# One-column waiting products ahead of the attention values, and VectorE's last rotary product ahead of the refining steps

## The chip, the cores and the metric

The program runs on one core of a Trainium2 chip. The metric is the device time of one execution in microseconds. The kernel before took 2904.12 us (median of 3 runs, 2901.47 to 2907.11).

## What is computed

`x` and `ctx` are 64 sequences of 64 tokens with 128 features. A gated cross-attention is added to `x` once; then six layers follow on the normalised result, each a local attention with 16 heads of 64 and a gated feed-forward network. The changed code stands in the six layers:

```python
def attn_layer(x, Wqkv, qs, ksc, Wo):
    q, k, v = jnp.split(x @ Wqkv, 3, -1)
    q = l2norm(q) * qs
    k = l2norm(k) * ksc
    q = q * cos * scale + rotate_half(q) * sin * scale
    k = k * cos * inv + rotate_half(k) * sin * inv
    out = local_attention(q, k, v)
    return out.transpose(0, 2, 1, 3).reshape(b, n, INNER) @ Wo

for i in range(6):
    x = attn_layer(shift_tokens(x), Wqkv[i], q_scale[i], k_scale[i], Wo[i]) + x
    x = ffn_layer(shift_tokens(x), ln_g[i], ln_b[i], W1[i], b1[i], W2[i], b2[i]) + x
```

`l2norm` divides each head by its length; `local_attention` is a softmax over a window of 32 back, times the values.

## The kernel before

The 4096 tokens are cut into tiles of 128 (two sequences). Two tiles are a pair, and 16 pairs make a layer: 96 pairs over the six layers. Everything lies in on-chip memory; each engine has a program of its own, written out by hand, whose `step(k, q, L)` is called once per pair and works on several pairs at different stages. Engines wait for each other through semaphores, and the order within a step is the order of the calls. The first five (TensorE, VectorE) steps of a layer are written out, the others run in a hardware loop.

For a pair `p` and half `a`: TensorE projects into six banks (`project`, L673 to L675, three products of 512 columns); ScalarE squares the four q and k banks (L1094) and copies the values (L1103); VectorE multiplies the same banks with the rotary tables (`rotary`, L1480) and sums the squares (L1467). When all eight banks of the pair are summed, VectorE refines the inverse lengths in nine small steps on 128x64 numbers (`newton_ops`, L1513 to L1532). GpSimd adds the two rotary halves (`rotary_sum`, L444) and scales them with these inverse lengths (`scale_qk`, L453). TensorE transposes the result (L747), makes scores (L758, L764), transposes probabilities (L777) and multiplies them with the values (`values`, L795, 64 products of 64x64). The feed-forward products are L817, L824, L837 and L850; L808 is the output product.

`values` waits for up to three or four semaphores, and then calls `carry_wait`, whose product bears one of the waits. It writes one column of the bank that the values then overwrite:

```python
def carry_wait(col=0):
    mm(OT[0][:, col:col + 1], identb[:], identb[:, 0:1], start=True, stop=True)
```

The first operand behind the output is the stationary one, of 128 rows and 128 columns in bfloat16 (the identity), the second the moving one with one column. In the trace each product has two rows: LDWEIGHTS under PEld and MATMUL under PE. L536 is this product. It runs twice a pair, 192 times in all: ahead of the first half's values, where it follows the products L850, and ahead of the second half's, where it follows a projection (L675). The second waits for ScalarE's copies L1142 of the first half's result.

On VectorE the end of a step reads (lines 1673 to 1677):

```python
                rotary(k, 1, 2)
                sum_squares(k, 1, 3)
                newton_ops(k)
                rotary(k, 1, 3)
                ffn_hidden(k - 3, 0)
```

The first transposes of the pair on TensorE (L747) wait for this last rotary product (its bank is written again) and for the first scaling by GpSimd.

Of the kernel before, what the change touches and what calls it, by code (L numbers as in the profile page):

```python
# [68 lines left out]
def transformer_program(nc, x, ctx_in, wgate, bgate, outnorm, wqkv, qscale, kscale, wo, w1, w2, vec,  # L69
                        rot_c, band_c, causal_c, out):  # L70
    with ExitStack() as stack:
        def sb(name, shape, dt=F32):
            return stack.enter_context(nc.sbuf_tensor(name, shape, dt))
# [25 lines left out]
        OT = [O0, O1]  # L99
# [7 lines left out]
        identb = sb("identb", [128, 128], BF16)  # L107
# [137 lines left out]
        def g3(ap, n):  # L245

            return ap.rearrange("p (a n) -> p a n", n=n)
# [27 lines left out]
        def live(p):  # L275

            return not isinstance(p, int) or 0 <= p < PAIRS

        def ahead(p, a=0, u=0):

            return isinstance(p, int) and p == 0 and a == 0 and u < 4

        def since(eng, signal, count):

            if not isinstance(count, int) or count > 0:
                eng.wait_ge(signal, count)

        def opening(q, d):

            return isinstance(q, int) and q == d  # L290

        def local(q, d):

            return (q - d) % NQUAD if isinstance(q, int) else q - d
# [236 lines left out]
        def _(pe):  # L531
            mm = nc.tensor.matmul

            def carry_wait(col=0):

                mm(OT[0][:, col:col + 1], identb[:], identb[:, 0:1], start=True, stop=True)  # L536


            def context_transposes(u):
# [751 lines left out]
        def _(dve):  # L1291
# [168 lines left out]
            def sum_squares(p, a, u, hoisted=False):  # L1460

                if not live(p) or (ahead(p, a, u) and not hoisted):
                    return
                n, c = 2 * p + a, 4 * a + u
                dve.wait_ge(sq_done, 4 * n + u + 1)
                since(dve, newton, NEWTON * p)
                v.tensor_reduce(ss[:, 8 * c:8 * c + 8], g3(sq[:, u, :], DH), AX_X, ALU.add).then_inc(ss_red, 1)  # L1467

            def rotary(p, a, u, hoisted=False):

                if not live(p) or (ahead(p, a, u) and not hoisted):
                    return
                n, c = 2 * p + a, 4 * a + u
                dve.wait_ge(sq_done, 4 * n + u + 1)
                since(dve, add_done, 4 * n + u - 7)
                o, bk = (u % 2) * 2 * DH, UNIT[a][u]
                both = cr_ur[:, :, c, :].rearrange("p v (h n) -> p v h n", n=DH)
                twice = g3(bk[:], DH).unsqueeze(1).broadcast_to([128, 2, 8, DH])
                table = tabs[:, o:o + 2 * DH].rearrange("p (v n) -> p v n", v=2).unsqueeze(2).broadcast_to([128, 2, 8, DH])
                tt(both, twice, table, ALU.mult).then_inc(rope_done, 1)  # L1480
# [27 lines left out]
            def norm_op(p, k):  # L1508

                y, b, c = nwt[:, 0, :], nwt[:, 1, :], nwt[:, 2, :]  # L1510
                if k == 0:
                    dve.wait_ge(ss_red, 8 * p + 8)
                    op = ts(ss[:], ss[:], 1e-24, None, ALU.max)  # L1513
                else:
                    dve.wait_ge(newton, NEWTON * p + k)
                    if k == 1:
                        op = ts(y.bitcast(I32), ss[:].bitcast(I32), -0.5, MAGIC, ALU.mult, ALU.add)
                    elif k == 2:
                        op = tt(b, y, y, ALU.mult)
                    elif k == 3:  # L1520
                        op = tt(c, b, ss[:], ALU.mult)
                    elif k == 4:
                        op = stt(b, c, -10.0 / 3.0, c, ALU.add, ALU.mult)
                    elif k == 5:
                        op = stt(y, b, 5.0, y, ALU.add, ALU.mult)
                    elif k == 6:
                        op = tt(b, y, y, ALU.mult)
                    elif k == 7:
                        op = stt(c, b, -0.5 * 0.375 ** 3, ss[:], ALU.mult, ALU.mult)
                    else:  # L1530
                        since(dve, rv_done, 8 * p)
                        op = stt(rinv[:], c, 1.5 * 0.375, y, ALU.add, ALU.mult)  # L1532
                op.then_inc(newton, 1)

            def newton_ops(p):

                if live(p):
                    for k in range(NEWTON):
                        norm_op(p, k)

            def row_max(p, a):

                if not live(p):
                    return
                n = 2 * p + a
                dve.wait_ge(s_mm, n + 1)
                v.tensor_reduce(smax[:, a, :], g3(S_[:], S), AX_X, ALU.max).then_inc(s_max, 1)  # L1547

            def row_shift(p, a):

                if not live(p):
                    return
                n = 2 * p + a
                dve.wait_ge(s_max, n + 1)
                since(dve, pt_mm, n - 1)
                tt(g3(es[:, a, :], S), g3(S_[:], S), bc(smax[:, a, :], S), ALU.subtract).then_inc(s_sub, 1)  # L1556

            def row_sum(p, a):

                if not live(p):  # L1560
                    return
                n = 2 * p + a
                dve.wait_ge(e_exp, n + 1)
                v.tensor_reduce(ssum[:, a, :], g3(es[:, a, :], S), AX_X, ALU.add).then_inc(e_sum, 1)  # L1564

            def row_inverse(p, a):

                if not live(p):
                    return
                n = 2 * p + a  # L1570
                dve.wait_ge(e_sum, n + 1)
                since(dve, pn_ready, n - 1)
                v.reciprocal(sinv[:, a, :], ssum[:, a, :]).then_inc(e_inv, 1)  # L1573
# [15 lines left out]
            def ffn_scale(f):  # L1589

                if not live(f):
                    return
                dve.wait_ge(frs_done, f + 1)
                since(dve, w1_mm, 3 * f)
                tt(fxn[:], CEB[:, 0:256], frs[:], ALU.mult).then_inc(fn_step, 1)

            def ffn_hidden(f, c):

                if not live(f):
                    return  # L1600
                dve.wait_ge(gelu_done, 3 * f + c + 1)
                rows = slice(0, FCH[c])
                stt(fh[rows, c, :], UPB[c][rows, 256:512], vecs[rows, 3 + c:4 + c], fh[rows, c, :], ALU.add,
                    ALU.mult).then_inc(h_ready, 1)
# [9 lines left out]
            def new_tables_at(p, first, L):  # L1614

                if not first or isinstance(L, int):
                    return
                dve.wait_ge(rope_done, 8 * p)
                tt(tabs[:], rot_base[:], scales[:, bass.ds(L, 1), :, :].rearrange("p o a b -> p (o a b)"),
                   ALU.mult).then_inc(tabs_ready, 1)  # L1620
                dve.wait_ge(tabs_ready, L + 1)
                dve.wait_ge(w1_ready, L)
                ts(gain[:], vecs_all[:, bass.ds(L * NVEC, 1)], 1.0, None, ALU.mult).then_inc(gain_ready, 1)
# [19 lines left out]
            def step(k, q, L):  # L1643

                new_tables_at(k, opening(q, 0), L)
                rotary(k, 0, 0)
                sum_squares(k, 0, 0)
                rotary(k, 0, 1)
                sum_squares(k, 0, 1)
                ffn_hidden(k - 4, 1)  # L1650
                rotary(k, 0, 2)
                rotary(k, 0, 3)
                row_max(k - 1, 0)
                ffn_hidden(k - 4, 2)
                row_shift(k - 1, 0)
                sum_squares(k, 0, 2)
                sum_squares(k, 0, 3)
                row_sum(k - 1, 0)
                rotary(k, 1, 0)
                row_inverse(k - 1, 0)  # L1660
                row_max(k - 1, 1)
                ffn_scale(k - 3)
                row_shift(k - 1, 1)
                rotary(k, 1, 1)
                residual(k - 2, local(q, 2))
                row_sum(k - 1, 1)
                row_inverse(k - 1, 1)
                sum_squares(k, 1, 0)
                ffn_residual(k - 4, local(q, 4))
                new_vectors_at(k - 3, opening(q, 3), L)  # L1670
                sum_squares(k, 1, 1)
                sum_squares(k, 1, 2)
                rotary(k, 1, 2)
                sum_squares(k, 1, 3)
                newton_ops(k)
                rotary(k, 1, 3)
                ffn_hidden(k - 3, 0)
                end_adds_at(q, L)

            for q in range(5):  # L1680
                step(q, q, 0)
# [55 lines left out]
```

## Time and profile before

| | |
|---|---|
| median of 3 runs | 2904.12 us |
| profiled execution | 2906.13 us |
| its span (first to last instruction) | 2904.3 us |
| TensorE products (PE) | 2803.0 us, 97% |
| TensorE weight loads (PEld) | 2284.4 us, 79% |
| VectorE (DVE) | 2644.7 us, 91% |
| ScalarE (ACT) | 2307.3 us, 79% |
| GpSimd (POOL) | 2361.8 us, 81% |
| mean granted TensorE clock | 0.988 |
| chain that ended last | PE 88%; issue 4%; DVE 4%; ACT 2%; POOL 2% |

Busy time is the time in which an engine had an instruction running; weight loads overlap products. The chain is followed back from the last instruction, at each step to what released it.

### The profile page before, as it was taken

The page shows a single profiled execution, that of the slowest core. Times are in us where ns is not written, and L with a number is a line of the kernel's source. Part 1 is how long each engine was busy: PE and PEld are TensorE (multiplying, and loading weights), DVE is VectorE, ACT ScalarE, POOL GpSimd, SP SyncE. Part 2 cuts the span into 40 slices and gives each one's busy share as a digit, 9 for nine tenths or more (in the row PEclk, how much of TensorE's full clock was granted, in tenths as well). Part 3 has the DMA queues.
Part 4 walks back from the last instruction along what each step waited for, and adds up shares of the span by engine and source line. Part 5 has one row for each costly group of instructions (what it writes and reads, how often), then busy time and mean ns, then how long its engine had stood idle before and what let it go on. Part 6 is the DMA issues. An engine that isn't in the chain of part 4 may idle for free.

```text
span 2904.3 us, 106555 instructions
## 1 busy us (share of the span) xinstructions
PE 2803.0 (97%) x38735; PEld 2284.4 (79%) x38735; DVE 2644.7 (91%) x3955; ACT 2307.3 (79%) x4230; POOL 2361.8 (81%) x2207
## 2 busy tenths in 40 slices
PE   7889999999999999999999999999999999999998
PEld 3668888788888878888878888878888877888886
DVE  5589999999999999999999999989999999999995
ACT  3467888878888878888788888878888888888885
POOL 2678888888888888888888888888888888888883
PEclk8799999999999999999999999999999999999999
DMA  4000000000000000000000000000000000000001
GB/s 134 24 2 2 0 0 0 0 14 27 1 0 0 0 14 27 1 0 0 0 2 21 20 0 0 0 1 14 27 1 0 0 1 14 5 1 0 0 0 30
DMA packets 21369, 27.88 MB, mean 10 GB/s; under 512 B 4896, under 2 KB 18208, under 8 KB 20384
## 3 DMA queue, kind: packets, MB, share of 16 engines
q1 hardware_dynamic: 21152, 24.99, 2.7%
q8 instruction: 136, 2.23, 0.3%
q14 instruction: 81, 0.66, 0.1%
HBM read 22.89 MB, written 2.10 MB: 9 GB/s over the span
## 4 chain that ended last, share of the span: by engine, by line
PE 88%; issue 4%; DVE 4%; ACT 2%; POOL 2%; POOLq 0%; DVEq 0%; ACTq 0%
PE o L808 11%; PE s L764 7%; PE o L795 7%; PE o L747 6%; PE p L747 5%; PE s L777 5%; PE p L837 5%; PE p L673 5%; PE p L674 4%; PE p L675 4%; PE p L850 4%; PE s L837 3%; PE o L673 2%; PE o L674 2%; PE o L675 2%
## 5 line engine op out<-in xcount | busy, mean ns | idle before, releaser
L444 POOL TENSOR_TENSOR arena<-arena 128x512 f32<-128x512 f32 x768 | 974.8, 1286 | 56.5 <-POOL xs_lo L432 43.6
L453 POOL TENSOR_TENSOR arena<-arena,rinv 128x512 f32<-128x512 f32 x768 | 777.8, 1044 | 188.9 <-DVE rinv L1532 188.9
L1467 DVE TENSOR_REDUCE ss<-sq 128x8 f32<-128x512 f32 x768 | 498.5, 669 | 0.5 <-ACT sq L1094 0.5
L462 POOL TENSOR_TENSOR es<-es,sinv 128x1024 f32<-128x1024 f32 x192 | 365.2, 1902 | 115.3 <-DVE sinv L1573 108.0
L1122 ACT ACTIVATE es<-es 128x1024 f32<-128x1024 f32 x192 | 203.5, 1060 | 247.5 <-DVE es L1556 242.3
L808 PE MATMUL o<-oT,wo_s 128*128 128x256 f32 x1536 | 357.1, 385 | 0.0
L1480 DVE TENSOR_TENSOR arena<-p,tabs 128x1024 f32<-128x1024 f32 x288 | 350.2, 1216 | 7.1 <-ACT sq L1094 6.1
L1480 DVE TENSOR_TENSOR arena<-o,tabs 128x1024 f32<-128x1024 f32 x288 | 350.5, 1217 | 2.8 <-ACT sq L1094 2.2
L808 PEld LDWEIGHTS o<-oT,wo_s 128*128 128x128 f32 x1536 | 284.0, 190 | 41.2
L1547 DVE TENSOR_REDUCE smax<-s 128x16 f32<-128x1024 f32 x192 | 229.5, 1196 | 75.1 <-PE s L764 75.0
L673 PE MATMUL p<-w_hi,xs_hi 128*128 128x512 f32 x576 | 289.5, 503 | 1.8 <-ACT vt L1103 1.0
L1131 ACT COPY pT<-s 128x1024 f32<-128x1024 f32 x192 | 194.7, 1014 | 75.4 <-PE s L777 72.9
L747 PEld LDWEIGHTS p<-ident,arena 128*128 128x128 f32 x1536 | 192.1, 141 | 61.7 <-issue 4.1
L747 PE MATMUL p<-ident,arena 128*128 128x128 f32 x1536 | 231.6, 273 | 6.9 <-DVE arena L1480 4.2
L1480 DVE TENSOR_TENSOR arena<-t,tabs 128x1024 f32<-128x1024 f32 x192 | 233.8, 1218 | 4.3 <-ACT sq L1094 1.3
L747 PE MATMUL o<-ident,arena 128*128 128x128 f32 x1536 | 236.2, 276 | 1.5 <-ACT kT L1113 0.5
L1564 DVE TENSOR_REDUCE ssum<-es 128x16 f32<-128x1024 f32 x192 | 233.1, 1214 | 3.0 <-ACT es L1122 2.9
L1556 DVE TENSOR_TENSOR es<-s,smax 128x1024 f32<-128x1024 f32 x192 | 232.8, 1213 | 0.2
L764 PEld LDWEIGHTS s<-kT,qT 64*64 64x64 f32 x12288 | 196.6, 134 | 43.5 <-issue 43.5
L674 PE MATMUL p<-w_lo,xs_hi 128*128 128x512 f32 x576 | 229.2, 398 | 0.0
L675 PE MATMUL p<-w_hi,xs_lo 128*128 128x512 f32 x576 | 226.8, 394 | 0.0
L764 PE MATMUL s<-kT,qT 64*64 64x64 f32 x12288 | 223.0, 221 | 0.0
(235 smaller groups left out, 6809.0 us busy)
## 6 DMA issues: line engine op xcount, KB each, us to landing
w_raw<-in_wqkv SPq DMA_DIRECT2D x6, 1536.0 KB, 6.9
wo_s<-in_wo SPq DMA_DIRECT2D x6, 512.0 KB, 3.7
out_x<-xtok SPq DMA_DIRECT2D x8, 256.0 KB, 2.5
w_raw<-in_w SPq DMA_DIRECT2D x6, 341.0 KB, 4.0
xtok<-in_x SPq DMA_DIRECT2D x3, 512.0 KB, 7.1
arena<-in_ctx SPq DMA_DIRECT2D x3, 512.0 KB, 7.2
w_s<-in_w SPq DMA_DIRECT2D x6, 192.0 KB, 3.5
oT<-in_w SPq DMA_DIRECT2D x3, 341.0 KB, 5.6
```

The lines of the kernel that those rows point to most:

```text
L444: gps.tensor_tensor(total, cosine, sine[:, :, ::-1, :], ALU.add).then_inc(add_done, 1)
L453: gps.tensor_tensor(g3(ad[:, c, :], DH), g3(ad[:, c, :], DH), bc(rinv[:, 8 * c:8 * c + 8], DH), ALU.mult).then_inc(rv_done, 1)
L462: gps.tensor_tensor(g3(es[:, a, :], S), g3(es[:, a, :], S), bc(sinv[:, a, :], S), ALU.mult).then_inc(pn_ready, 1)
L673: mm(bk[:], xh, wh, start=True, stop=False)
L674: mm(bk[:], xh, wl, start=False, stop=False)
L675: mm(bk[:], xl, wh, start=False, stop=True).then_inc(qkv_mm, 1)
L747: last = nc.tensor.transpose(bk[:, k * 128:(k + 1) * 128], ad[:, 4 * a + u, k * 128:(k + 1) * 128], ident[:])
L764: last = mm(SC[h][HALVES[x], c:c + 64], qT[HALVES[h], a, K, s * 64:s * 64 + 64], kT[HALVES[h], a, K, s * 64:s * 64 + 64], start=False, sto ...
L808: last = mm(WOB[:, 0:256], wo_s[:, k, :], oT[:, k, :], start=(k == 0), stop=(k == 7))
L1467: v.tensor_reduce(ss[:, 8 * c:8 * c + 8], g3(sq[:, u, :], DH), AX_X, ALU.add).then_inc(ss_red, 1)
L1480: tt(both, twice, table, ALU.mult).then_inc(rope_done, 1)
L1564: v.tensor_reduce(ssum[:, a, :], g3(es[:, a, :], S), AX_X, ALU.add).then_inc(e_sum, 1)
```

## The change

Two edits. The carrying product takes one column of the identity as stationary operand and writes one row instead of 128, in one column as before. And VectorE's `rotary(k, 1, 3)` is called ahead of `newton_ops(k)`. The waits, and the order on every other engine, are the same.

```diff
             def carry_wait(col=0):
 
-                mm(OT[0][:, col:col + 1], identb[:], identb[:, 0:1], start=True, stop=True)
+                mm(OT[0][0:1, col:col + 1], identb[:, 0:1], identb[:, 0:1], start=True, stop=True)
...
                 sum_squares(k, 1, 2)
                 rotary(k, 1, 2)
                 sum_squares(k, 1, 3)
+                rotary(k, 1, 3)
                 newton_ops(k)
-                rotary(k, 1, 3)
                 ffn_hidden(k - 3, 0)
```

TensorE in the loop over a layer's pairs, around the carrying product of the second half, before (the shape is the output's):

```order
L673 MATMUL s<-w_hi,xs_hi 128x512
L674 MATMUL s<-w_lo,xs_hi 128x512
L675 MATMUL s<-w_hi,xs_lo 128x512
L786 ISA
L536 MATMUL o<-identb 128x1
L795 MATMUL o<-pT,vt 64x64 x32
```

The same place, changed, as a piece of the difference:

```order
 L675 MATMUL s<-w_hi,xs_lo 128x512
 L786 ISA
-L536 MATMUL o<-identb 128x1
+L536 MATMUL o<-identb 1x1
 L795 MATMUL o<-pT,vt 64x64 x32
```

Nothing moves there; one product has another form.

VectorE at the end of a step, before:

```order
L1480 TENSOR_TENSOR arena<-t,tabs 128x2x512
L1467 TENSOR_REDUCE ss<-sq 128x8
L1513 TENSOR_SCALAR ss<-ss 128x64
L1517 TENSOR_SCALAR nwt<-ss 128x64
L1519 TENSOR_TENSOR nwt<-nwt 128x64
L1521 TENSOR_TENSOR nwt<-nwt,ss 128x64
L1523 SCALAR_TENSOR_TENSOR nwt<-nwt 128x64
L1525 SCALAR_TENSOR_TENSOR nwt<-nwt 128x64
L1527 TENSOR_TENSOR nwt<-nwt 128x64
L1529 SCALAR_TENSOR_TENSOR nwt<-nwt,ss 128x64
L1532 SCALAR_TENSOR_TENSOR rinv<-nwt 128x64
L1480 TENSOR_TENSOR arena<-p,tabs 128x2x512
```

The same rows, changed:

```order
L1480 TENSOR_TENSOR arena<-t,tabs 128x2x512
L1467 TENSOR_REDUCE ss<-sq 128x8
L1480 TENSOR_TENSOR arena<-p,tabs 128x2x512
L1513 TENSOR_SCALAR ss<-ss 128x64
L1517 TENSOR_SCALAR nwt<-ss 128x64
L1519 TENSOR_TENSOR nwt<-nwt 128x64
```

The rotary product of the last bank (`arena<-p,tabs`) has moved from behind the nine steps to ahead of them.

## Rows read from the trace of the kernel before

**Rows 1.** Busy time of the span from the page; busy time in one pair.

```profile
PE 2803.0 (97%) x38735; PEld 2284.4 (79%) x38735; DVE 2644.7 (91%) x3955; ACT 2307.3 (79%) x4230; POOL 2361.8 (81%) x2207
...
core 0: us, PE busy (x) PEld busy (x) DVE busy (x) ACT busy (x) POOL busy (x), PEclk, DMA share, GB/s
1500.00:1527.77 27.77, 27.76 (x385) 22.88 (x385) 26.46 (x40) 23.09 (x43) 24.01 (x24) 1.00 0.01 2
```

**Rows 2.** Order of time, TensorE's products at place one: start, length, instruction.

```profile
1510.12 0.17 PE L536 MATMUL o<-identb 128*128 128x1 bf16 x1
1510.21 1.16 PE L795 MATMUL o<-pT,vt 64*64 64x64 f32 x64
```

**Rows 3.** Order of time, weight loads at place one; bracket: idle before.

```profile
1509.90 0.10 PEld L536 LDWEIGHTS o<-identb 128*128 128x128 bf16 x1
1510.21 1.02 PEld L795 LDWEIGHTS o<-pT,vt 64*64 64x64 f32 x64 [0.21 <-issue]
```

**Rows 4.** Order of time, the opening's transposes and gate product (128*8).

```profile
30.22 0.49 PE L558 MATMUL t<-ident,sq 128*128 128x128 f32 x3
30.64 0.60 PE L569 MATMUL s<-xT,fh 128*8 128x512 f32 x1
...
30.64 0.10 PEld L569 LDWEIGHTS s<-xT,fh 128*8 128x8 f32 x2 [0.17 <-issue]
```

**Rows 5.** Order of time, transposes followed by a 128*128 product.

```profile
1521.34 0.49 PE L747 MATMUL p<-ident,arena 128*128 128x128 f32 x3
1521.66 0.38 PE L817 MATMUL t<-fx,centring 128*128 128x256 f32 x1
```

**Rows 6.** Order of time around place two: products, loads, ScalarE.

```profile
1514.77 0.40 PE L674 MATMUL s<-w_lo,xs_hi 128*128 128x512 f32 x1
1515.01 0.39 PE L675 MATMUL s<-w_hi,xs_lo 128*128 128x512 f32 x1
...
1515.37 0.10 PEld L536 LDWEIGHTS o<-identb 128*128 128x128 bf16 x1 [0.41 <-issue]
1515.50 1.02 PEld L795 LDWEIGHTS o<-pT,vt 64*64 64x64 f32 x64
...
1511.50 1.07 ACT L1103 COPY vt<-p 128x512 f32<-128x512 f32 x2 [0.83 <-PE o L795]
...
1514.09 1.08 ACT L1142 COPY oT<-o 128x512 f32<-128x512 f32 x2
```

**Rows 7.** Order of time, VectorE around the nine small steps.

```profile
882.59 0.20 DVE L1513 TENSOR_SCALAR ss<-ss 128x64 f32<-128x64 f32 x1
882.82 1.27 DVE L1517 TENSOR_SCALAR nwt<-ss 128x64 int32<-128x64 int32 x1
...
885.83 1.22 DVE L1480 TENSOR_TENSOR arena<-p,tabs 128x1024 f32<-128x1024 f32 x1
886.96 0.47 DVE L1603 SCALAR_TENSOR_TENSOR fh<-p,vecs,fh 128x256 f32<-128x256 f32 x1
887.50 1.22 DVE L1480 TENSOR_TENSOR arena<-t,tabs 128x1024 f32<-128x1024 f32 x1
```

**Rows 8.** Order of time, GpSimd in the same stretch.

```profile
882.75 1.29 POOL L444 TENSOR_TENSOR arena<-arena 128x512 f32<-128x512 f32 x1 [0.27 <-POOL xs_lo L432]
886.09 6.05 POOL L453 TENSOR_TENSOR arena<-arena,rinv 128x512 f32<-128x512 f32 x6 [2.05 <-DVE rinv L1532]
```

**Rows 9.** One line's instructions: rotary products, ns of one (min/median/max).

```profile
L1480 DVE TENSOR_TENSOR arena<-p,tabs x288: 1210/1215/1226, 139.0 to 2849.0; 128x1024 f32<-128x1024 f32 x144
```

**Rows 10.** Order of time, TensorE's first transposes of the pair.

```profile
888.06 0.60 PE L747 MATMUL p<-ident,arena 128*128 128x128 f32 x4
```

**Rows 11.** Order of time, ScalarE's square in the same stretch.

```profile
886.78 0.60 ACT L1094 ACTIVATE sq<-t 128x512 f32<-128x512 f32 x1
```

**Rows 12.** Order of time, the first pair: VectorE, GpSimd, TensorE.

```profile
155.93 0.85 DVE L1513 TENSOR_SCALAR ss<-ss 128x64 f32<-128x64 f32 x1
...
158.91 6.05 POOL L453 TENSOR_TENSOR arena<-arena,rinv 128x512 f32<-128x512 f32 x6 [2.18 <-DVE rinv L1532]
...
160.22 0.84 PE L747 MATMUL p<-ident,arena 128*128 128x128 f32 x4 [3.14 <-DVE arena L1480]
```

## The prediction

> **What bounds the kernel now.** I read the page's busy shares first, then the busy time of each engine in one repeat of the loop, then single stretches in order of time around the two edited places. TensorE's products fill 97% of the span, VectorE 91% [rows 1]; in one repeat of 27.77 us TensorE is busy for 27.76 and VectorE for 26.46 [rows 1]. So a repeat (one "pair", 96 in all) ends with TensorE's own row of products, and an edit counts where it lengthens or shortens that row. The reader is to see three things in the rows: when the carrying product and its weight load start against their neighbours, what TensorE waited for there, and how VectorE's nine small steps stand beside GpSimd's work.
>
> **Part 1, the carrying product, ahead of the first half's values (place one).** Now: the load of the carrying product's 128 columns of weights starts at 1509.90, inside the FFN products before it; its product starts at 1510.12 and the values at 1510.21 [rows 2, 3]. The load is hidden, and 0.09 us pass between the carrying product and the values. The new product has one column of weights and one output row. The nearest product in this trace is the gate product of the opening, whose array form reads 128*8 (eight weight columns), as the new one's will read 128*1. There the load was not issued ahead: it starts at 30.64 together with its product, after 0.17 of idle on the load side [rows 4], though three 128*128 transposes were running. Three such transposes started at 30.22, so the narrow product came 0.42 later; where the same three (0.49 long as well) are followed by another 128*128 product, that comes 0.32 later (1521.34 to 1521.66) [rows 5]. Going from 128*128 to a narrow form so costs 0.10 by these rows, and the 0.09 from the carrying product (128*128) to the values (64*64) is the same thing, since a product of one column has next to nothing to stream. Bounds for the first step of the changed row, wide FFN product to narrow carrying product: 0 (if only the output shape changes and the array does not) and 0.10. I take 0.095, between the two rows, because the gate product is the nearest relative. The second step, narrow to 64*64, stays at 0.09. Cost: 96 x 0.095 = **+9.1 us**.
>
> The Trainium skill, TensorEngine Tiling (Array Packing), Tiling Modes, says that changing the tiling mode, not merely the tile, drains TensorE; it lists 128x32 as a mode of its own. By that page the change pays one more drain per carrying product; the trace agrees for the gate product with 0.10 us.
>
> **Does it pass through?** At place one TensorE doesn't wait, so the 0.095 moves everything behind it. At place two TensorE waits for ScalarE's evacuation of the first half's values (1514.09 and 1.08 long, over at 1515.17 [rows 6]). A wait could swallow the delay, but ScalarE's row itself starts behind the values of place one: it idled 0.83 for them before its copy at 1511.50 [rows 6]. So that release moves by the same 0.095, and all of it stays.
>
> **Part 1, place two (second half's values).** The last wide product starts at 1515.01, the carrying load at 1515.37, the values' load at 1515.50 [rows 6]. The product before it starts at 1514.77, so one of 512 columns takes 0.24; a switch takes 0.10 more, and the array is free by 1515.35 [rows 6]: the load at 1515.37 is held by the wait, and the first switch is over before. It costs nothing here; were the wait gone, it would cost the 0.095 of place one. From load to values 0.13 pass, against 0.09 from product to values at place one, so some 0.04 of it is the load of 128 columns. The gate product starts with its load at 30.64 [rows 4], with nothing between. Bounds for the saving: 0 and 0.04; I take 0.03. Gain: 96 x 0.03 = **-2.9 us**.
>
> **Part 2, VectorE's last rotary product ahead of the nine small steps.** No work is added. The nine steps stretch from 882.59 (L1513) to the rotary product behind them at 885.83, and one of them, L1517, took 1.27 where L1513 took 0.20 [rows 7]. It ends at 884.09, 0.05 behind the end of GpSimd's sum L444 (882.75 with 1.29, so 884.04) [rows 7, 8]. I read this as a small step that waits until GpSimd's instruction is through. The rotary product from such a bank lasts 1.210 to 1.226 in all 288 instances [rows 9], whatever GpSimd does, so it is not held. Moved ahead, it runs from 882.59 for 1.14 (its step to the next instruction: 885.83 to 886.96 [rows 7]) and fills the time that was waited. L1513 then starts at 883.73 and is held to 884.09. Today seven steps follow that point, until 885.83, so 0.25 each; then eight will, one more: the last ends 0.25 later than now, not 1.14 later. GpSimd's first scaling (886.09, six in 6.05, so 1.01 each [rows 8]) ends at 887.35 in place of 887.10; TensorE takes it at 888.06 [rows 10]. Slack 0.7 remains; cost nothing. If that cover were gone (Newton steps a full 1.14 later) TensorE would be late by 0.2 to 0.3.
>
> VectorE itself gets to L1603 (886.96 now [rows 7]) some 0.87 us earlier, 1.14 less 0.25 and a rounding. It then meets its next rotary product, which needs ScalarE's square (886.78 with 0.60, over at 887.38) and starts at 887.50 already now [rows 7, 11]. This turns into idle time in front of that; with TensorE at 27.76 of 27.77 nobody else can use them. Gain nothing.
>
> Fill and drain: in the first pair TensorE stood still for 3.14 until 160.22 [rows 12]. There L1513 starts at 155.93 and is held too (0.85 instead of 0.20), so of 1.14 some 0.65 is regained and the steps end 0.5 later; GpSimd's first scaling goes from 158.91 to 159.4, ends at 160.45 and TensorE starts 0.2 to 0.3 late [rows 12]. The last pair is of the same kind. Bounds for each: 0 and 1.14. I take 0.3 twice: **+0.6 us**.
>
> **Sum.** +9.1 - 2.9 + 0.6 = +6.8 us. The profiled execution took 2906.13 with a span of 2904.30, so it would take 2912.9; the median of the three runs shown is 2904.12, 2.0 below it, so the forecast for the median is **2910.9 us**, 0.23% slower. I treat 0.2% (5.8 us, the threshold 2909.9) as what a measurement of this kernel can tell from no change.
>
> **Rivals.**
> *The array is not switched (0.14).* If the one-row output leaves the array as it is, place one costs nothing and only place two gains: -2.9 + 0.6, so 2901.8. For it: the new product still reads all 128 input rows. Against: the 128*8 rows.
> *Place two pays as well (0.09).* If the wait does not cover the first switch, because it starts only when the load is released, both places cost 0.095: 18.2 + 0.6, so 2922.9. For it: the load at 1515.37 is only 0.02 behind the time at which the array is free. Against: the load at 30.64 came without extra time behind its own wait.
> *The load was what lay on the path, faster (0.10).* If the 0.09 between the carrying product and the values is the carrying load's own 0.10 [rows 3] and not a switch, one column takes it away at both places: 192 x 0.09 = 17.3, so 2904.1 - 17.3 + 0.6 = 2887.4. It decides if narrow weights no longer hold up the values' load. Against: at place one the load is over (1510.00) before the product starts (1510.12), and the eight-column load of the opening is 0.10 long too.
> The Trainium skill, TensorE: Matmul & The Clock Gate, LDWEIGHTS, gives a load time of columns over 1.2 in ns: 107 for 128 columns, 1 for one; by that figure alone, an estimate, 192 loads would save 20 us. The rows here disagree in so far as eight columns are recorded no shorter, and a hidden load saves nothing.
> *The small steps move by the full 1.14 (0.05).* If L1517's long time is its own and not GpSimd's hold, TensorE is 0.3 late at L747 in each pair: 28 + 6.8, so 2939.0. Against: the end of the hold, 0.05 behind L444's.
>
> **How the numbers follow.** Forecast 0.62; the rivals 0.14, 0.09, 0.10, 0.05. The forecast's own spread (0.09 or 0.10 for the switch, 0 to 0.04 for the load, 0 to 2 for the ends) is 2906 to 2916; somewhat over half of it lies above 2909.9: 0.36 slower, 0.26 the same. Slower 0.36 + 0.09 + 0.05 = 0.50; same 0.26 + 0.14 = 0.40; faster 0.10. For 8 in 10 the range takes in the forecast, the unswitched array and most of the case where place two pays: 2901 to 2920.
>
> **What the changed profile would show.** Right: the carrying load at place one starts with its product and no longer 0.22 ahead of it, the product comes 0.1 further behind the FFN products, and the values 0.09 behind that. At place two load to values 0.10 instead of 0.13. The row of nine small steps starts 1.14 later behind the rotary product, ends about 0.3 later and is some 0.9 shorter; VectorE busy falls by up to 96 x 0.9 = 86 us (of 2644.7 [rows 1]) while the span does not. Wrong: a carrying load still ahead of its product (rival one), values less than 0.05 behind the carrying product (rival three), idle time of TensorE ahead of L747 in the loop (rival four), or a pair shorter than 27.77 us.

## The result and the profile after

The changed kernel took 2917.49 us (median of 7 runs, 2914.88 to 2919.5), the kernel before on the same chip 2907.11 (7 runs, 2901.47 to 2910.18). The ratio is 1.0034, with a 95% interval of 1.0024 to 1.0043: slower by 10.4 us (7 to 12.5), where +6.8 was forecast. The predicted 2910.9 lies 6.6 below the measured median; 3.0 of that is that the kernel before itself had a median of 2907.11 here and not 2904.12.

| | before | after |
|---|---|---|
| profiled execution | 2906.13 us | 2919.5 us |
| its span | 2904.3 us | 2917.7 us |
| PE | 2803.0 us | 2817.5 us |
| VectorE | 2644.7 us | 2569.3 us |
| mean granted TensorE clock | 0.988 | 0.985 |
| chain that ended last, PE | 88% | 84% |

The page after, busy time, which answers to [rows 1]:

```profile
PE 2817.5 (97%) x38735; PEld 2286.3 (78%) x38735; DVE 2569.3 (88%) x3955; ACT 2309.7 (79%) x4230; POOL 2359.8 (81%) x2207
```

VectorE lost 75.4 us of busy time, and TensorE's grew by 14.5. TensorE has two kinds of pairs: steps that are written out (five at the start of each layer) and steps of the hardware loop (eleven a layer, so 66 of 96, with ten returns to the loop's start). Busy time over one pair of each kind, cut at the first output product (L808), before; the columns are the span, then busy time and instructions of PE, PEld, DVE, ACT, POOL, then the clock:

```profile
872.41:900.57 28.16, 27.72 (x390) 22.99 (x384) 26.55 (x40) 23.31 (x43) 23.57 (x23) 1.00 0.00 0
1503.69:1531.46 27.77, 27.76 (x390) 22.92 (x385) 26.46 (x40) 23.10 (x43) 24.28 (x23) 1.00 0.01 2
```

And after:

```profile
876.94:905.13 28.19, 27.84 (x391) 22.96 (x385) 25.66 (x40) 23.33 (x43) 23.57 (x23) 1.00 0.00 0
1510.93:1538.81 27.88, 27.87 (x392) 22.90 (x385) 25.56 (x40) 23.12 (x43) 24.19 (x23) 1.00 0.01 2
```

The written-out pair (second line) became 0.11 us longer, the loop pair (first line) only 0.03. The loop pair was 0.39 longer to begin with, and there TensorE is busy for 27.72 of 28.16.

**Place one.** Products and weight loads of the written-out pair, after; they answer to [rows 2, 3]:

```profile
1516.07 1.46 PE L850 MATMUL p<-fh,w_s 128*128 128x256 f32 x6
1517.45 0.16 PE L536 MATMUL o<-identb 128*1 128x1 bf16 x1
1517.55 1.16 PE L795 MATMUL o<-pT,vt 64*64 64x64 f32 x64
...
1517.45 0.08 PEld L536 LDWEIGHTS o<-identb 128*1 128x1 bf16 x1 [0.33 <-issue]
```

Before, the load stood 0.22 ahead of its product; now both start at 1517.45, and the values still follow 0.10 later. From the start of the first L850 to the carrying product 1.38 pass; before it was 1.30 (in the loop pair, 877.54 to 878.84). Counted from L808, the carrying product moved from 6.43 (1503.69 to 1510.12) to 6.52.

**Place two**, after, answers to [rows 6]:

```profile
1522.35 0.39 PE L675 MATMUL s<-w_hi,xs_lo 128*128 128x512 f32 x1
1522.75 0.16 PE L536 MATMUL o<-identb 128*1 128x1 bf16 x1
...
1522.72 0.08 PEld L536 LDWEIGHTS o<-identb 128*1 128x1 bf16 x1 [0.41 <-issue]
1522.84 1.02 PEld L795 LDWEIGHTS o<-pT,vt 64*64 64x64 f32 x64
```

The load starts 0.37 behind L675 (before 0.36, from 1515.01 to 1515.37), and the values' load follows at 0.12 (before 0.13). The expected saving of 0.03 is at most 0.01.

**VectorE**, in a loop pair, answers to [rows 7]; behind it GpSimd [rows 8], ScalarE [rows 11] and TensorE [rows 10]:

```profile
887.00 1.22 DVE L1480 TENSOR_TENSOR arena<-p,tabs 128x1024 f32<-128x1024 f32 x1
888.13 0.47 DVE L1513 TENSOR_SCALAR ss<-ss 128x64 f32<-128x64 f32 x1
888.63 0.19 DVE L1517 TENSOR_SCALAR nwt<-ss 128x64 int32<-128x64 int32 x1
...
890.56 0.48 DVE L1603 SCALAR_TENSOR_TENSOR fh<-p,vecs,fh 128x256 f32<-128x256 f32 x1
892.05 1.22 DVE L1480 TENSOR_TENSOR arena<-t,tabs 128x1024 f32<-128x1024 f32 x1 [1.01 <-ACT sq L1094]
...
887.26 1.28 POOL L444 TENSOR_TENSOR arena<-arena 128x512 f32<-128x512 f32 x1 [0.28 <-POOL xs_lo L432]
890.82 3.05 POOL L453 TENSOR_TENSOR arena<-arena,rinv 128x512 f32<-128x512 f32 x3 [2.27 <-DVE rinv L1532]
...
891.33 0.60 ACT L1094 ACTIVATE sq<-t 128x512 f32<-128x512 f32 x1
...
892.62 0.60 PE L747 MATMUL p<-ident,arena 128*128 128x128 f32 x4
```

L1517 is down from 1.27 to 0.19. The hold is now L1513's: started at 888.13, it ends at 888.60, 0.06 behind the end of GpSimd's sum (887.26 with 1.28, so 888.54). The steps and L1603 come off early, and VectorE idles 1.01 ahead of the next rotary product, waiting for ScalarE's square. GpSimd waits 2.27 instead of 2.05, and its first scaling starts 0.32 later behind the same point of VectorE's row (3.82 from 887.00 to 890.82, against 3.50 from 882.59 to 886.09). TensorE takes the first scaling at 892.62 without a wait; that scaling (1.04 of the three in 3.05) is over at some 891.9.

The groups of the page say the same for the whole span, after:

```profile
L453 POOL TENSOR_TENSOR arena<-arena,rinv 128x512 f32<-128x512 f32 x768 | 777.6, 1043 | 215.6 <-DVE rinv L1532 215.6
L1480 DVE TENSOR_TENSOR arena<-t,tabs 128x1024 f32<-128x1024 f32 x192 | 234.1, 1219 | 80.4 <-ACT sq L1094 80.1
L747 PE MATMUL p<-ident,arena 128*128 128x128 f32 x1536 | 232.7, 274 | 8.5 <-POOL arena L453 4.5
```

Before, the idle times of these three groups were 188.9, 4.3 and 6.9. So 75.4 us of VectorE's work became 76 us of its idle time.

**The profile's 13.4 us are not all the change's.** In the profiled run the clock was lower too, for instance where TensorE enters the fifth layer. The stretch there, before and after; the third number from the end is the granted clock, as a share of 2.4 GHz:

```profile
1936.00:1951.00 15.00, 11.04 (x111) 8.63 (x110) 12.03 (x18) 10.66 (x22) 11.61 (x12) 0.89 0.01 3
```

```profile
1942.00:1959.00 17.00, 12.59 (x115) 10.00 (x114) 12.80 (x22) 12.01 (x23) 13.02 (x14) 0.80 0.02 3
```

At such an entry TensorE has stood still for up to 4.2 us, and behind that the granted clock is 0.50, or 1.2 GHz, for a while (before, from 1942.3 to 1945.6). The mean clock varies from run to run of the same kernel: the seven runs of the changed kernel have 0.985 (2919.5, 2919.5 and 2918.03 us) to 0.987 (2914.88). The medians over many runs are therefore the better measure of the whole.

**Between two such entries the clock is 1.00, and there the trace measures to 0.1 us.** Fourteen pairs of the fourth layer, cut from L808 to L808, five without a return of the loop and nine with one, before and after:

```profile
1503.69:1896.21 392.52, 388.63 (x5383) 321.36 (x5377) 371.74 (x548) 325.31 (x587) 330.55 (x309) 1.00 0.02 8
```

```profile
1510.93:1904.51 393.58, 390.00 (x5383) 321.00 (x5376) 360.29 (x548) 325.42 (x587) 330.16 (x309) 1.00 0.02 8
```

Before, the same stretch of the other four layers behind the first takes 392.45 to 392.55. The change costs 1.1 us here, and 5.7 over such stretches of all six layers (eleven pairs in the first). The rest of the difference lies in the opening, the fill, the drain and the layer changes, where the clock differs too.

### The profile page after: what moved, and what is told of

Its sections match the earlier page's. It is cut to its first block, busy times and chain, and to the rows that moved or that the text cites. A ratio compares the mean times of both kernels' runs of the same rounds, so it can differ in the third digit from the quotient of the medians.

```text
span 2917.7 us, 106555 instructions
## 1 busy us (share of the span) xinstructions
PE 2817.5 (97%) x38735; PEld 2286.3 (78%) x38735; DVE 2569.3 (88%) x3955; ACT 2309.7 (79%) x4230; POOL 2359.8 (81%) x2207
## 2 busy tenths in 40 slices
DMA packets 21369, 27.88 MB, mean 10 GB/s; under 512 B 4896, under 2 KB 18208, under 8 KB 20384
## 4 chain that ended last, share of the span: by engine, by line
PE 84%; issue 5%; POOL 5%; DVE 3%; ACT 2%; POOLq 0%; ACTq 0%; DVEq 0%
PE o L808 11%; PE s L764 6%; PE o L795 6%; PE o L747 5%; PE p L747 5%; PE s L777 5%; PE p L837 5%; PE p L673 5%; PE p L674 4%; PE p L675 4%; PE p L850 4%; PE s L837 3%; PE o L673 2%; PE o L674 2%; PE o L675 2%
## 5 line engine op out<-in xcount | busy, mean ns | idle before, releaser
L808 PE MATMUL o<-oT,wo_s 128*128 128x256 f32 x1536 | 358.8, 387 | 0.0
L808 PEld LDWEIGHTS o<-oT,wo_s 128*128 128x128 f32 x1536 | 285.2, 190 | 41.7
L673 PE MATMUL p<-w_hi,xs_hi 128*128 128x512 f32 x576 | 290.3, 504 | 1.4 <-ACT vt L1103 1.1
L675 PE MATMUL p<-w_hi,xs_lo 128*128 128x512 f32 x576 | 227.2, 394 | 0.0
L795 PE MATMUL o<-pT,vt 64*64 64x64 f32 x12288 | 223.8, 222 | 0.0
```

The source lines that it names most:

```text
L673: mm(bk[:], xh, wh, start=True, stop=False)
L675: mm(bk[:], xl, wh, start=False, stop=True).then_inc(qkv_mm, 1)
L795: last = mm(OT[s][HALVES[h], K * 64:K * 64 + 64], vt[HALVES[s], a, hd * DH:(hd + 1) * DH], pT[HALVES[s], a, c:c + 64], start=True, stop=True)
L808: last = mm(WOB[:, 0:256], wo_s[:, k, :], oT[:, k, :], start=(k == 0), stop=(k == 7))
```

## The experiments

All but newton_late start from the kernel before. Each run comes with runs of the kernel before on the same chip: their medians were 2908.99 (33 runs) for the first four, 2909.45 (30) for the next four, 2908.86 (9) for the last three.

**narrow_only: the first edit alone.**

```diff
-                mm(OT[0][:, col:col + 1], identb[:], identb[:, 0:1], start=True, stop=True)
+                mm(OT[0][0:1, col:col + 1], identb[:, 0:1], identb[:, 0:1], start=True, stop=True)
```

> Edit one alone (narrow carrying product at both places, VectorE's order as before). Theory S (the cost is one more array switch at place one): the time is 8 to 12 us over the kernel before, as the changed kernel's 10 us; the carrying load at place one starts with its product; a pair among the first five of a layer is 0.09 to 0.11 us longer. Rival N (the cost comes from the small steps that end later): 0 to 3 us over the kernel before.

2913.75 us (11 runs), ratio 1.0013 (1.0004 to 1.0023): +4.8, between the two ranges. The switch at place one is there as forecast, and yet only about half of 9.1 arrives. The stretch of the fourth layer takes 393.46 (from 1508.32), 0.9 more than before.

**rotary_only: the second edit alone.**

```diff
+                rotary(k, 1, 3)
                 newton_ops(k)
-                rotary(k, 1, 3)
```

> Edit two alone (VectorE's last rotary product ahead of the nine small steps, wide carrying product). Theory S: within 3 us of the kernel before; VectorE's busy time falls by 70 to 80 us, its idle time ahead of the rotary product of bank t rises by about as much, first and last pair up to 0.5 us longer each. Rival N: 5 to 10 us slower than the kernel before, with TensorE idle ahead of its transposes (L747) in the loop.

2911.42 us (11 runs), ratio 1.0013 (1.0004 to 1.0022): +2.4, as small as expected but not nothing. The stretch of the fourth layer takes 392.54 (from 1502.92), as before. TensorE's waits, before and then here (us in total, times, longest):

```profile
PE p L747 <- POOL arena L453: 2.2, 5, 0.8
```

```profile
PE p L747 <- POOL arena L453: 4.6, 8, 1.4
```

TensorE waits for GpSimd's scaling eight times in the whole span, not once a pair: the slack holds in the loop.

**narrow_one and narrow_two: the narrow product at one place only.**

```diff
-                carry_wait()
+                if a == 0:
+                    mm(OT[0][0:1, 0:1], identb[:, 0:1], identb[:, 0:1], start=True, stop=True)
+                else:
+                    mm(OT[0][:, 0:1], identb[:], identb[:, 0:1], start=True, stop=True)
```

(narrow_two has the two products the other way round.)

> The narrow carrying product ahead of the first half's values alone (place one); place two and VectorE as before. Theory S: nearly all of the cost of edit one, 7 to 11 us over the kernel before. A rival W (the wait at place two takes the delay up, or the cost sits at place two): under 4 us.

> The narrow carrying product ahead of the second half's values alone (place two); place one and VectorE as before. Theory S: the switch is over before the wait ends, so between 3 us less and 2 us more than the kernel before; from the carrying load to the values' load 0.12 to 0.13 us as before, since the changed kernel shows no saving there. Rival W: 5 to 10 us over the kernel before.

narrow_one: 2915.57 us (11 runs), 1.0021 (1.0012 to 1.003), +6.6. narrow_two: 2909.12 (11 runs), 1.0001 (0.9992 to 1.001), +0.1. The +6.6 is a little under the 7 to 11 expected, and far from the rival's 0 to 4. The cost is place one's; over the whole kernel place two neither costs nor saves.

That place two costs nothing hangs on its wait. In the written-out steps of the first layer the wait is over in time: before, the carrying product came 0.24 behind L675 there (264.12 to 264.36), where other pairs have 0.39 to 0.44. In such a pair narrow_two pays at place two:

```profile
263.98 0.39 PE L675 MATMUL s<-w_hi,xs_lo 128*128 128x512 f32 x1
264.30 0.16 PE L791 MATMUL o<-identb 128*1 128x1 bf16 x1
```

The step is 0.32, and the pair became 0.07 longer (27.62 to 27.69). Only a few pairs of this kernel are of that kind.

**cols_96 and cols_64: how narrow is narrow.** The carrying product with 96 columns and rows; cols_64 has 64 in all three places.

```diff
-                mm(OT[0][:, col:col + 1], identb[:], identb[:, 0:1], start=True, stop=True)
+                mm(OT[0][0:96, col:col + 1], identb[:, 0:96], identb[:, 0:1], start=True, stop=True)
```

> The kernel before with the carrying product at 96 weight columns and 96 output rows instead of 128 (VectorE's order as before). Theory S (what costs at place one is that the array changes its form for a narrow product): with 96 columns the form printed stays 128*128, the step from L850 to L536 stays at about 0.215 us as before (narrow_only 0.307), and the time is that of the kernel before, -2 to +2 us. Rival N (the cost comes with fewer weight columns or output rows themselves): the step from L850 to L536 grows in part, by 0.02 us or more, and the time by 1 us or more.

> The kernel before with the carrying product at 64 weight columns and 64 output rows. Theory S: the form is 128*64, another form than 128*128 and than the 64*64 of the values, so the switch is paid as with one column: L850 to L536 at about 0.31 us, time +3 to +8 us over the kernel before. Rival A (only the narrowest form, 32 columns or fewer, costs): 0.215 us and -2 to +2 us.

cols_96: 2909.97 us (11 runs), 1.0005 (0.9996 to 1.0014), +0.5. cols_64: 2916.42 (8 runs), 1.0026 (1.0015 to 1.0036), +7.0. Place one of a loop pair, cols_96: the form is printed 128*96, not 128*128 as expected, but the load is ahead of the product again and the product comes 1.29 behind L850.

```profile
871.16 1.46 PE L850 MATMUL p<-fh,w_s 128*128 128x256 f32 x6
872.45 0.17 PE L536 MATMUL o<-identb 128*96 128x1 bf16 x1
872.55 1.16 PE L795 MATMUL o<-pT,vt 64*64 64x64 f32 x64
...
872.24 0.12 PEld L536 LDWEIGHTS o<-identb 128*96 128x96 bf16 x1
```

The same place in cols_64: load and product start together, 1.39 behind L850, and the values come 0.12 later instead of 0.09 or 0.10.

```profile
880.11 1.46 PE L850 MATMUL p<-fh,w_s 128*128 128x256 f32 x6
881.50 0.19 PE L536 MATMUL o<-identb 128*64 128x1 bf16 x1
881.62 1.16 PE L795 MATMUL o<-pT,vt 64*64 64x64 f32 x64
...
881.50 0.11 PEld L536 LDWEIGHTS o<-identb 128*64 128x64 bf16 x1 [0.33 <-issue]
```

So 96 columns cost nothing, while with 64 and with one the load is not issued ahead and the switch is paid; widths between 64 and 96 were not run here. (L837 has a form of 128*85 in every pair: it follows four transposes by 0.44, 891.21 to 891.65, as the 128*128 of L817 does, 890.34 to 890.78.) The Trainium skill, TensorEngine Tiling (Array Packing), Tiling Modes, says that changing the mode drains TensorE, and a change of the tile alone doesn't; these runs agree in so far as a change of width costs from 128 to 64 and not from 128 to 96, and put the price at 0.09 us between 128-column products and a narrow one.

**narrow_twice: per switch or per product.**

```diff
-                carry_wait()
+                mm(OT[0][0:1, 0:1], identb[:, 0:1], identb[:, 0:1], start=True, stop=True)
+                mm(OT[0][0:1, 0:1], identb[:, 0:1], identb[:, 0:1], start=True, stop=True)
```

> The kernel before with two one-column products in a row at both places (VectorE's order as before). Theory S (the cost is the change of the array's form, paid once per change): the second narrow product follows the first by 0.03 us or less, L850 to the first stays at 0.31 us, and the time is that of narrow_only to 4 us above it, so +4 to +9 us over the kernel before. Rival P (each narrow product costs its 0.09 us): the second follows the first by 0.09 us, +13 us or more over the kernel before.

2913.18 us (11 runs), 1.0017 (1.0008 to 1.0026), +3.7, just under the expected +4 to +9. Place one:

```profile
881.05 0.16 PE L788 MATMUL o<-identb 128*1 128x1 bf16 x1
881.07 0.16 PE L789 MATMUL o<-identb 128*1 128x1 bf16 x1
881.16 1.16 PE L796 MATMUL o<-pT,vt 64*64 64x64 f32 x64
```

The second follows after 0.02, the values after 0.09: the change of form is paid, not the product. The whole time proves less: from the second layer on, this kernel's loop pairs are 28.13 to 28.15 long, shorter than before (28.17; the last section comes back to it), while its written-out pairs are longer than narrow_only's (27.93 and 27.88).

**rotary_loop: the second edit in the hardware loops only.**

```diff
-                newton_ops(k)
+                if isinstance(q, int):
+                    newton_ops(k)
                 rotary(k, 1, 3)
+                if not isinstance(q, int):
+                    newton_ops(k)
```

> The kernel before with the last rotary product ahead of the nine small steps in the hardware loops alone; the written-out steps (five at each layer's start, and the last four) as before. Wide carrying product. Theory S (edit 2's +2.4 us lies in the written-out pairs, the fill and the drain, and nothing in the loops): -2 to +1 us against the kernel before, and the written-out pairs take no longer than before. Rival L (it lies in the loops or at their entry): +2 us or more.

2909.82 us (11 runs), 1.0004 (0.9995 to 1.0013): +0.4. In the loops the reordering costs nothing, though VectorE idles there as well (56.3 us ahead of the rotary product from bank t, 55.9 of them for the square). The 2.4 us of rotary_only would so belong to the written-out steps, the fill and the drain; the intervals of the two runs overlap, but the traces show one place. From the kernel's first L808 to its third, two pairs of the fill, 53.65 us pass before (199.16 to 252.81) and 53.66 in rotary_loop (198.68 to 252.34), but 54.55 in rotary_only (195.34 to 249.89) and 54.57 after (200.57 to 255.14). So 0.9 of the second edit's cost lies in the fill. Where the remaining 1.5 lie, or whether they are noise, was not shown.

**newton_late: the slack of GpSimd's first scaling.** From the changed kernel:

```diff
-                newton_ops(k)
                 ffn_hidden(k - 3, 0)
+                newton_ops(k)
```

> The changed kernel with the nine small steps called behind the two FFN operations (L1603) that follow them, so they end a further 0.4 us later. Theory S (GpSimd's first scaling is over about 0.8 us before TensorE takes it in a loop pair): TensorE does not wait there, and outside of fill, drain and written-out pairs nothing changes; 0 to +3 us against the changed kernel. Rival E (the slack is already used up by edit 2, and its 2.4 us come from that): +5 us or more, and idle time of TensorE ahead of L747 in the loop pairs.

3075.39 us (5 runs), 1.0575 (1.056 to 1.0589). By its signs this is the rival's result, but the edit was not the one that the expectation priced, so it doesn't decide: the FFN operation isn't only 0.4 long, it waits for ScalarE. VectorE, GpSimd and TensorE in a loop pair:

```profile
899.66 0.48 DVE L1603 SCALAR_TENSOR_TENSOR fh<-p,vecs,fh 128x256 f32<-128x256 f32 x1 [2.12 <-ACT fh L1188]
900.06 0.18 DVE L1513 TENSOR_SCALAR ss<-ss 128x64 f32<-128x64 f32 x1
...
902.47 4.05 POOL L453 TENSOR_TENSOR arena<-arena,rinv 128x512 f32<-128x512 f32 x4 [4.60 <-DVE rinv L1532]
...
903.57 0.65 PE L747 MATMUL p<-ident,arena 128*128 128x128 f32 x4 [1.56 <-POOL arena L453]
```

L1603 waits 2.12 for its input and the nine steps stand behind it; they start some 2.5 later instead of 0.4 (2.12 and the 0.40 from L1603 to L1513). GpSimd waits 2.33 longer than after (4.60 less 2.27), and TensorE stands still for 1.56: of 2.33, some 0.8 was covered. So the slack after the change is about 0.8, as read above (891.9 to 892.6), and TensorE pays for what exceeds it: 158 us more than the changed kernel over 96 pairs, 1.64 each.

**written_wide and written_narrow: TensorE's loop written out.** Both, from the kernel before; written_narrow has the one-column product besides.

```diff
-            for q in range(5):
+            for q in range(NQUAD):
                 step(q, q, 0)
-            with pe.Fori(5, NQUAD) as q:
-                step(q, q, 0)
             with pe.Fori(1, DEPTH) as L:
-                for q in range(5):
+                for q in range(NQUAD):
                     step(NQUAD * L + q, q, L)
-                with pe.Fori(5, NQUAD) as q:
-                    step(NQUAD * L + q, q, L)
```

> The kernel before with TensorE's hardware loop over a layer's pairs written out (all 16 steps of a layer one behind the other; the loop over the layers stays). Wide carrying product, VectorE's order as before, the other engines keep their loops. Theory S (a loop pair takes 28.17 us and a written-out pair 27.77 because TensorE's return to the loop's start costs 0.4 us): some 60 of the 66 loop pairs become up to 0.4 us shorter, 15 to 25 us faster than the kernel before. Rival B (something else than TensorE's loop, such as ScalarE's or VectorE's own, makes these pairs longer): -5 to +2 us.

> The same with the one-column carrying product at both places (VectorE's order as before). Theory S (the switch costs 0.105 us in every pair, and in loop pairs most of it is given back at the return to the loop's start and in the wait at place two, which exist there alone): against written_wide the loss is +7 to +12 us, more than narrow_only's +4.8 against the kernel before. Rival W (it is given back elsewhere, at ScalarE's or GpSimd's hand-overs, loop or not): +2 to +5 us against written_wide.

written_wide: 2889.32 us (5 runs, 2887.45 to 2891.65), ratio 0.9934 (0.992 to 0.9948). written_narrow: 2898.19 (5 runs, 2895.28 to 2898.93), 0.9965 (0.9952 to 0.9979). A pair that stood in the loop and is now written out takes 27.78 in the one (from 867.38) and 27.88 in the other (from 865.68). The stretch of the fourth layer:

```profile
1496.24:1885.41 389.17, 388.87 (x5383) 320.77 (x5377) 370.28 (x548) 324.42 (x587) 330.02 (x309) 1.00 0.03 9
```

```profile
1495.55:1886.23 390.68, 390.31 (x5383) 320.40 (x5377) 371.08 (x548) 324.48 (x587) 330.45 (x309) 1.00 0.03 9
```

Between the two lie 1.5 us, against the 0.9 between narrow_only and the kernel before. The medians lie 8.9 apart, against 4.8: without the loop every pair pays its 0.10. In the first layer, where place two doesn't wait, a pair pays 0.17 (27.62 from 336.36 in written_wide, 27.79 from 332.37 in written_narrow). And written_wide, which has neither of the two edits, is faster than both kernels of this case.

## Why the prediction was right or wrong

**Direction and range: right.** The time lies in 2901 to 2920 and on the forecast's side, and the switch that was to cost it is there. Its sum had the wrong make-up, though, in four places.

**"+0.095 x 96" at place one: the size was right, the multiplier wrong.** The switch is 0.09 in the trace, and where it arrives undiminished (written_narrow against written_wide) the whole is 8.9 us. But the pair the prediction called "one repeat of the loop" [rows 1] was a written-out one. 66 of 96 pairs are loop pairs. From the second layer on they are 28.16 long and not 27.77, and in most of them 0.03 or less remains (28.16 to 28.19); in the first layer they are 28.02 and 0.05 remains. The kernel got +4.8 to +6.6 by narrow_only and narrow_one.

**"All of it stays": wrong in the loop.** Half of what is lost goes at place two and half behind the return to the loop's start, which follows the values of place two. These values, the load and the product of the first L673 behind the return, in the loop pair of the kernel before:

```profile
884.26 1.16 PE L795 MATMUL o<-pT,vt 64*64 64x64 f32 x64
885.80 0.40 PE L673 MATMUL t<-w_hi,xs_hi 128*128 128x512 f32 x1 [0.38 <-issue]
...
885.56 0.19 PEld L673 LDWEIGHTS t<-w_hi,xs_hi 128*128 128x128 f32 x1 [0.27 <-issue]
```

And after:

```profile
888.85 1.16 PE L795 MATMUL o<-pT,vt 64*64 64x64 f32 x64
890.35 0.40 PE L673 MATMUL t<-w_hi,xs_hi 128*128 128x512 f32 x1 [0.34 <-issue]
...
890.15 0.19 PEld L673 LDWEIGHTS t<-w_hi,xs_hi 128*128 128x128 f32 x1 [0.27 <-issue]
```

Counted from the pair's first L808 (872.41 and 876.94), the values moved by 0.06 (11.85 to 11.91) and the load by 0.06 (13.15 to 13.21), but its product only by 0.02 (13.39 to 13.41): the gap between load and product gave way. At place two the step from L675 to L536 had already gone from 0.44 (883.72 to 884.16) to 0.40, as in the written-out pairs, which gave 0.04 of place one's 0.09 back. The prediction's reasoning, that an edit counts in full on an engine that is full, held only where the engine was in fact full.

**"-2.9" at place two: not there.** narrow_two measured +0.1, and load to values fell by 0.01 at most. That the wait covers the switch there was right, and so was the price without it: in the first layer's written-out pairs the step grew by 0.08 (0.24 to 0.32). The 0.03 had been the difference of two intervals, 0.13 from the load and 0.09 from the product; in the changed trace the same difference stands (0.12 and 0.09), so it belongs to the step from a load that was waited for to its product, and not to the number of columns.

**"+0.3 twice" for the second edit: too small.** It measured +2.4 (interval about 1 to 6). The fill alone costs 0.9, because two of its pairs become longer (26.58 to 27.04 and 27.07 to 27.51) where the prediction counted one wait of 0.3; for the drain no figure free of the clock was found. In the loops it was nothing, as forecast. L1513 was held for 0.06 past GpSimd's sum, VectorE's gain did turn into idle time ahead of the next rotary product, and the slack of GpSimd's scaling was read as 0.7 and measured as 0.8.

The errors offset each other, and that the forecast came as near as it did is in part luck: 2.5 too much at place one (9.1 against narrow_one's 6.6), 3 too few at place two, 1.8 too few at the second edit. The parts' medians add up to 9.1 (6.6, 0.1 and 2.4), or to 7.2 with narrow_only's 4.8 for both places; the whole change measured 10.4 (7 to 12.5 by its interval). That the combination costs more than its parts isn't shown.

**The rivals.** "The array is not switched" fell with the load at 1517.45. "Place two pays as well" fell with narrow_two, except where the wait is over in time. "The load was what lay on the path" fell with the values still 0.10 behind the carrying product. "The small steps move by 1.14" didn't come about, but newton_late shows what it would have been like: about 1.6 us a pair when they move by some 2.5.

## What to carry to other kernels

Before an effect is multiplied by the number of repeats, cut one repeat of each kind out of the trace, written out and in the hardware loop, and compare their lengths: a difference between them (0.39 here) is idle time that can swallow a delay, and that is worth removing by itself. Where the time of the whole kernel scatters by several us, compare such stretches at a clock of 1.00 as well. A product that does no work isn't made cheaper by fewer weight columns if that changes the array's form between its neighbours; keep it in the form of the product ahead (here 96 columns did, 64 did not). And before an operation is put in front of others in an engine's row, look at when its inputs arrive, not only at how long it runs.

## What had not been expected of the hardware

TensorE's return to the loop's start costs 0.39 us, and what follows it keeps its own time. From the pair's first L808 to the first L675 behind the return, 13.86 passed before, 13.88 after, 13.86 in cols_96 (866.03 to 879.89) and 13.88 in cols_64 (874.98 to 888.86), although the values of place two came up to 0.09 later in these. The time isn't the return's alone, though: in the first layer of the kernel before, with the values at the same 11.85 (364.50 to 376.35), it is 13.72 (to 378.22). There, and in narrow_twice, the first product starts within 0.01 of its load (377.64 and 377.65; 887.80 and 887.81), where the later layers have the gap of 0.24 shown above. Something other than the load holds the product in that gap, and a delay ahead of it is taken up as long as the gap lasts. What it is was not found.

Written out, the steps took 27.78, and 60 returns of 0.39 make 23 us; 19.5 arrived.

The instruction queue tells that the loop's code wasn't fetched again at each return: from 860 to 1000 us of the kernel before, with five returns in it, the queue q8 moved no packet. Packets, MB and share over the whole, before and in written_wide:

```profile
q8 instruction: 136, 2.23, 0.3%
```

```profile
q8 instruction: 327, 5.36, 0.8%
```

Written out, 191 packets more are moved, and that is faster. The Trainium skill, Runtime: NRT & Kernel Launch, Instruction fetch mechanics, says that a taken branch stalls for a fetch if its target isn't in the engine's window, and that full unrolling is preferred where possible, for this among other reasons. The advice agrees with written_wide; this reason doesn't explain it, since no packet came in at these returns and they still cost 0.39.
